# First 32 attention units reordered around two score maxima; value quantization shared out between ScalarE and VectorE

## The chip, the cores and the metric

One core of one Trainium2 chip runs the program. The metric is device time in microseconds from launch to end. A core has five engines with in-order instruction queues, which meet only through semaphores: TensorE (PE in the views, PEld its weight loads), VectorE (DVE), ScalarE (ACT), GpSimd (POOL) and SyncE (SP), which here only issues DMAs.

## What is computed

2048 rows of 256 features (32 sequences of 64) go through four residual layers:

```
x = x + linear_attention(layernorm(x), ctx)    # features by relu, 16 heads of 16
x = x + ffn_ternary(layernorm(x))              # rms norm, 8-bit activations, ternary weights, GELU
x = x + attention_quant(layernorm(x), ctx)     # softmax over all 2048 keys
x = x + experts(layernorm(x))                  # 4 experts, silu(gate) * up
```

The third layer is the one that matters here. Queries and keys are rounded to 8 bits for each head and row; values for each of the 256 columns over all rows, `v / s` with `s = max|v| / 127`, rounded and multiplied back. For each of the 16 heads and each tile of 128 query rows the scores against all 2048 keys go through an exponential less the row's maximum, are rounded to 0 to 255, and multiply the values. A tile and a head are a unit: 16 tiles by 16 heads, 256 units.

## The kernel before

Three blocks follow each other; at the end of a block every engine waits for all others. The first, `weights` (L172), loads and turns weights. The second, `front` (L297), runs the first two layers, the keys, values and queries of the third, for 8 groups of 256 rows in a software pipeline: a step handles keys, values and the first layer of group l, the ffn of group l-1 and the queries of group l-2, on every engine in an order written out by hand (`step`: PE L635, ACT L780, DVE L958, POOL L1128). The third, `attention_and_experts` (L1479), runs the 256 units and then the experts. Queries of group 6 and the ffn and queries of group 7, which the front's last step leaves open, are done inside the first 32 units.

**End of the front.** With the last group VectorE finds the largest value of each column (`largest_value` L937, `value_scales` L942). `value_integers` (L948) then makes, for each of the two chunks of 128 columns, one multiplication by the reciprocal that also adds the rounding constant, 128x2048 in place, and one subtraction to bf16. TensorE turns them into four PSUM banks (`values_turned` L613) and ScalarE copies the four banks to `v_int` (L844 to L848). VectorE goes on, behind `value_integers`, with `hidden_scale` (L918) for both tiles, `hidden_integers` (L932), the division of the linear attention (L1099 to L1108) and the second `hidden_integers` (L1110). SP transposes both hidden tiles by DMA after their `hidden_integers`, waits for GpSimd's memset of a part of `v1T` (L1187, itself behind the value integers), and issues six query loads (`load_queries` L274) for attention's first two tiles.

**A unit of attention.** TensorE makes the scores in two halves of 1024 keys (`scores` L1648), each in a pair of PSUM banks. VectorE copies a half to SBUF and takes its maximum in one instruction: the first half L1916, the second L1924, which continues from the first's maximum. GpSimd turns the maximum into the exponential's bias (L2032), ScalarE makes the exponential as 8-bit integers (L1986) into one of four buffers, SP transposes it by DMA (`turn` L1601), GpSimd widens the bytes to bf16 (L2041, 5 units behind) and TensorE multiplies them with the values (L1751, 8 units behind). Four score buffers are there: a unit's first maximum waits for the exponential of four units before.

**The order within a step k.** All engines run `step` (L1726, L1907, L1976, L2021) unit by unit. TensorE: first half of unit k, the step's other work, second half of unit k-1 (it waits for the second maximum of unit k-2), value product of unit k-8. VectorE: the step's other work, first maximum of unit k, second maximum of unit k-1. The other work is `rest(k)`, a table of steps for each engine: PE L1686, DVE L1825, ACT L1955, POOL L2005, SP L1608. The second halves have one pair of banks. The first halves have two (`home` L1545), but up to step `SINGLE` (29) the second pair, banks 4 and 5, belongs to the other work, so a unit's first half waits for the first maximum of the unit before:

```python
            return SA[0] if at.first() and at.k < SINGLE else SA[at.k % 2]
...
                    if at.first() and 0 < at.k < SINGLE:
                        pe.wait_ge(max_a, at.k)
                    elif at.at_least(2):
                        pe.wait_ge(max_a, at.unit() - 1)
```

VectorE's table: step 2 adds the second ffn product of group 6 and takes moments; 4 normalizes it (`normed` L1778); 5 adds the output product of group 7 and takes moments; 7 normalizes and multiplies by the gain (L1844); 8 scales (L1848 to L1855); 9 and 10 round; 10 to 13 take the queries of group 6: out of PSUM (L1794), scale (L1803), division (L1813), integers (L1821); 14 and 15 scale the hidden tiles; 17 and 18 round them (L1889); 22 and 24 add the second product of group 7 and normalize; 28 to 31 take the queries of group 7. TensorE's products of two tiles in one step are the second ffn product (`second` L1671, steps 0 and 20) and `row_product` (L1663, steps 3, 8 and 26); three of the four halves of the hidden product stand in step 12 and the last in 13, and ScalarE's four GELUs (L1968) in its step 9, with a table load on either side.

## Time and profile before

| what | value |
|---|---|
| median of 3 runs | 1027.99 us (1025.17 to 1028.59) |
| the profiled execution | 1023.44 us, span 1021.7 us |
| mean granted TensorE clock over the span | 0.869 of full speed |
| busy: VectorE, PE, ScalarE, GpSimd | 86%, 71%, 70%, 64% of the span |
| first 32 units (first maximum of unit 0 to that of unit 32) | 269.50 to 386.41 us |

The span runs from the first to the last instruction; the execution's time includes what lies around it. A timeline row gives the start and the duration; a following instruction on the same engine can start before the first has drained. An idle time stands in brackets with what ended it. PEclk is the granted TensorE clock as a share of 2.4 GHz, 0.50 being 1.2 GHz. Names such as `ps<-kT,v1T` are the tiles written and read; `s_` marks attention's own tiles, `f_` the front's; `early` and `late` are two large buffers that hold one thing after another.

### The profile page before, as it was taken

Reading aid. Unit: us, or ns where it says so; the run is one execution under the profiler, and the core shown is the slowest. Engines: PE = TensorE matmul, PEld = TensorE weight load, DVE = VectorE, ACT = ScalarE, POOL = GpSimd, SP = SyncE. Lnnn points to the kernel's source line nnn. Section 1 sums busy time; section 2 is a strip of 40 time slices with the busy share of each in tenths; the row PEclk is TensorE's granted clock in tenths of the full one; section 3 lists DMA queues with packets and bytes.
Section 4 is the critical chain, followed back from the end, with each engine's and each line's share of the span. In section 5 each row is a group of like instructions: output and inputs, shape, how many; then the busy total and the mean of one; then the engine's idle time right before and its main releaser. Section 6 shows DMA issues by size and latency. Waiting matters only on the chain.

```text
span 1021.7 us, 22135 instructions
## 1 busy us (share of the span) xinstructions
PE 729.4 (71%) x7479; PEld 452.0 (44%) x7573; DVE 880.3 (86%) x1638; ACT 718.4 (70%) x778; POOL 652.6 (64%) x637
## 2 busy tenths in 40 slices
PE   5888888896465767666666766666667667667897
PEld 4667777775332333233323323333333323334797
DVE  1868888889688999899999999999999999996433
ACT  3474555553457777889999899989989899896220
POOL 3323223333135778789889889889889889899100
PEclk9999999998666677689998798798897898898799
DMA  7312444432224548876565565565565565556311
GB/s 260 60 28 48 78 87 83 88 67 45 56 52 79 114 83 181 175 122 121 106 124 117 110 124 114 113 121 113 112 120 114 111 124 113 114 112 127 49 42 42
DMA packets 358536, 103.38 MB, mean 101 GB/s; under 512 B 345670, under 2 KB 356188, under 8 KB 358492
## 3 DMA queue, kind: packets, MB, share of 16 engines
q1 hardware_dynamic: 358288, 102.81, 50.9%
q8 instruction: 23, 0.38, 0.1%
q14 instruction: 21, 0.17, 0.0%
q10 hardware_dynamic: 204, 0.02, 0.0%
HBM read 13.39 MB, written 3.15 MB: 16 GB/s over the span
## 4 chain that ended last, share of the span: by engine, by line
issue 29%; DVE 27%; PE 8%; DMA 4%; POOL 2%; DVEq 1%; SPq 1%; ACT 1%; POOLq 0%; ACTq 0%
DVE s_score L1916 14%; DVE s_score L1924 10%; DMA v1T<-s_prob 4%; PE ps L1326 2%; PE ps L1651 2%; POOL s_pT L2041 2%; PE ps L1285 1%; PE ps L1336 1%; PE ps L1751 1%; PE ps L1675 1%; PE ps L1310 1%; ACT s_prob L1986 0%; DVE qT L1412 0%; DVE qT L1426 0%; DVEq L1914 0%
## 5 line engine op out<-in xcount | busy, mean ns | idle before, releaser
L1986 ACT ACTIVATE s_prob<-s_score,s_bias,sq_tile 128x2048 uint8<-128x2048 f32 x256 | 535.8, 2093 | 85.5 <-POOL s_bias L2032 74.1
L1651 PE MATMUL ps<-kT,v1T 128*128 128x512 bf16 x937 | 348.1, 452 | 228.3 <-DVE s_score L1924 180.8
L2041 POOL TENSOR_SCALAR s_pT<-v1T 128x2048 bf16<-128x2048 uint8 x256 | 486.8, 1902 | 25.0 <-DMA v1T<-s_prob 5.4
L1924 DVE TENSOR_SCALAR_CACHE_REDUCE s_score<-ps,s_smax 128x1024 f32<-128x1024 f32 x256 | 327.2, 1278 | 7.1 <-PE ps L1651 7.1
L1916 DVE TENSOR_SCALAR_CACHE_REDUCE s_score<-ps 128x1024 f32<-128x1024 f32 x256 | 311.8, 1218 | 18.0 <-PE ps L1651 9.8
L1651 PEld LDWEIGHTS ps<-kT,v1T 128*128 128x128 bf16 x1024 | 63.4, 100 | 371.5 <-DVE s_score L1924 332.5
L1751 PEld LDWEIGHTS ps<-x_all,s_pT 128*128 128x128 bf16 x4096 | 148.9, 100 | 91.8 <-issue 40.7
L1751 PE MATMUL ps<-x_all,s_pT 128*128 128x16 bf16 x4096 | 146.1, 172 | 5.6 <-POOL s_pT L2041 5.5
L2032 POOL TENSOR_SCALAR s_bias<-s_smax,sq_tile 128x1 f32<-128x1 f32 x256 | 69.8, 273 | 82.7 <-DVE s_score L1924 35.5
L1163 POOL TENSOR_SCALAR f_k<-f_k 128x512 bf16<-128x512 f32 x8 | 4.9, 617 | 76.8 <-DVE f_k L1045 76.8
L1986 ACT ACTIVATION_READ_ACCUMULATOR s_prob<-s_score,s_bias,sq_tile 128x1 f32 x256 | 47.8, 187 | 0.0
L513 PE MATMUL ps<-f_ctxT,early 128*128 128x256 f32 x128 | 33.3, 408 | 2.0 <-ACT f_ctxT L749 2.0
L1412 DVE TENSOR_TENSOR qT<-ps,qT 128x1024 f32<-128x1024 f32 (+1 forms) x4 | 4.9, 1224 | 32.8 <-PE ps L1285 25.2
L1466 POOL TENSOR_SCALAR s_veps<-s_mv 128x4 f32<-128x4 f32 x4 | 0.9, 230 | 50.1 <-DVE s_mv L1420 48.3
L1326 PE MATMUL ps<-qT,late 128*128 128x128 f32 x256 | 32.0, 288 | 0.8 <-ACT qT L1384 0.8
L1326 PEld LDWEIGHTS ps<-qT,late 128*128 128x128 f32 x256 | 31.9, 204 | 1.4 <-issue 1.1
L586 PEld LDWEIGHTS ps<-f_v,f_kp 128*128 128x128 f32 x256 | 30.8, 197 | 1.3 <-issue 0.3
L586 PE MATMUL ps<-f_v,f_kp 128*128 128x68 f32 x256 | 30.3, 278 | 0.0
L556 PE MATMUL ps<-early,f_ctxT 128*128 128x256 f32 x128 | 29.6, 384 | 0.0
L513 PEld LDWEIGHTS ps<-f_ctxT,early 128*128 128x128 f32 x128 | 25.5, 205 | 6.8 <-ACT f_ctxT L749 2.6
L1132 POOL TENSOR_SCALAR f_var_a<-f_mv 128x2 f32<-128x2 f32 x8 | 1.8, 224 | 39.3 <-DVE f_mv L864 39.3
L556 PEld LDWEIGHTS ps<-early,f_ctxT 128*128 128x128 f32 x128 | 23.7, 190 | 3.2
(203 smaller groups left out, 924.8 us busy)
## 6 DMA issues: line engine op xcount, KB each, us to landing
v1T<-qT SPq DMA_DIRECT2D x32, 128.0 KB, 2.9
v1T<-s_prob SPq DMA_TRANSPOSE x256, 3.1
ctx<-in_ctx SPq DMA_DIRECT2D x8, 256.0 KB, 3.4
qT<-in_L_ffn_w SPq DMA_DIRECT2D x2, 1024.0 KB, 6.8
late<-in_L_ffn_gate_up_proj SPq DMA_DIRECT2D x4, 512.0 KB, 6.2
out<-qT SPq DMA_DIRECT2D x4, 512.0 KB, 2.7
x_all<-in_x SPq DMA_DIRECT2D x1, 1792.0 KB, 12.0
x_kept<-x_all SPq DMA_DIRECT2D x4, 256.0 KB, 2.6
```

Source lines behind the costliest of these rows:

```text
L513: last = pe.matmul(dst[:, oc * GR:oc * GR + GR], w[:, c, oc * P:oc * P + P], src[:, c, :], start=(c == 0), stop=(c == KC - 1))
L556: last = pe.matmul(bank(VK[i])[:, n * D:n * D + D], ctxT[:, c, i * P:i * P + P], w[:, c, :], start=(c == 0), stop=(c == KC - 1))
L586: last = pe.matmul(bank((PAIR0, PAIR1)[i] + j // 4)[:, n * (j % 4):n * (j % 4) + n], kp[:, i, j * P:j * P + P], v2[:, i, j].rearrange("p b ...
L1285: last = pe.matmul(self.both(self.OUT)[:, D * i:D * i + D], self.oT[:, c, :].rearrange("p (r e) -> p e r", e=E)[:, i, :], self.keep["wp"][ ...
L1326: last = pe.matmul(self.both((self.GATE, self.UP)[part])[:, cols], self.keep["gu"][:, c, e, n:n + P], self.yT[:, c, e * P:e * P + P], star ...
L1651: last = pe.matmul(bank((home(at), SB)[half] + n), q_tile[:, at.slot(), at.head() // 2, at.head() % 2, :], keep["kT"][:, at.head() // 2, c ...
L1751: last = pe.matmul(bank(O_BANK + v.slot())[:, cols], pT[:, v.k % NV, n, :], keep["v_int"][:, n, cols], start=(n == 0), stop=(n == KB - 1))
L1916: dve.tensor_scalar(score[:, n, 0:HALF], both(home(at)), 1.0, None, ALU.mult, ALU.max, accum_out=smax[:, n, 0:1]).then_inc(max_a, 1)
L1924: dve.tensor_scalar(score[:, n, HALF:ROWS], both(SB), 1.0, smax[:, n, 0:1], ALU.mult, ALU.max, accum_out=smax[:, n, 1:2]).then_inc(max_b, 1)
L1986: act.activation(prob[:, at.k % NP, :], score[:, n, :], ACT.Exp, bias=bias[:, n:n + 1], scale=sq_tile[:, at.slot(), 0, at.head():at.head() ...
L2032: pool.tensor_scalar(bias[:, at.k % NS:at.k % NS + 1], smax[:, at.k % NS, 1:2], sq_tile[:, at.slot(), 1, at.head():at.head() + 1], LN_UNSI ...
L2041: pool.tensor_scalar(pT[:, v.k % NV, :, :].rearrange("p (w j) q -> p w j q", j=2), words[:, v.k % NW, :].bitcast(U8).rearrange("p (w q j) ...
```

## The change

VectorE's `rest(k)` moves behind the first maximum of the step, so between the two maxima. TensorE's two-tile products are split into a tile a step. The tables of steps of all five engines are shifted accordingly, group 7's query work on VectorE stands in step 31 alone, and the second home of the first halves begins with unit 33, after a wait at the end of TensorE's step 31. In the front, ScalarE multiplies the values by the reciprocal and adds the rounding constant, ahead of its first hidden rounding; VectorE does its first `hidden_scale` before the subtractions, which wait for ScalarE chunk by chunk; two of the four value copies move to the end of VectorE's last step.

```diff
-                pe.wait_ge(v_step, 3 * KC + 2)
+                pe.wait_ge(v_step, 2 * KC + 2)
...
                     values_out(l.n + 1)
+                if l.live and not follows(l):
+                    act.wait_ge(v_step, KC + 2)
+                    for c in range(KC):
+                        act.activation(v1T[:, c, :], v1T[:, c, :], ACT.Copy, scale=vrec[:, c:c + 1], bias=ROUND
+                                       ).then_inc(v_evac, 1)
...
                     act.wait_ge(x_stored, 16 * AWAY // TPG)
-                    for n in range(KB // NB):
+                    for n in (0, 1):
...
             def value_integers():
-                dve.wait_ge(v_step, KC + 2)
...
                 for c in range(KC):
-                    dve.tensor_scalar(v1T[:, c, :], v1T[:, c, :], vrec[:, c:c + 1], ROUND, ALU.mult, ALU.add
-                                      ).then_inc(v_step, 1)
-                for c in range(KC):
-                    dve.wait_ge(v_step, KC + 2 + c + 1)
+                    dve.wait_ge(v_evac, c + 1)
...
                                       ROUND, ROUND, ALU.add, ALU.subtract).then_inc(qn_made, 1)
-                if l.live and not follows(l):
-                    value_integers()
...
                     hidden_scale(a, 0)
+                if l.live and not follows(l):
+                    value_integers()
...
                     due(dve, hs_step, 4 * (TPG * a.n + TPG))
+                if l.live and not follows(l):
+                    dve.wait_ge(x_stored, 16 * AWAY // TPG)
+                    for n in (2, 3):
+                        dve.wait_ge(v_turned, n + 1)
+                        dve.tensor_copy(value_blocks(n), bank16(VT[n])).then_inc(v_step, 1)
...
                 if l.live and not follows(l):
-                    pool.wait_ge(v_step, 3 * KC + 2)
+                    pool.wait_ge(v_step, 2 * KC + 2)
...
         X_BANK, Y_BANK, Z_BANK = 4, 5, 7
-        SINGLE = 29
+        SINGLE = BODY
...
         z_turned, q_turned, h_turned = sem("z_turned"), sem("q_turned"), keep["h_turned"]
-        X2_SIX, R_SIX, X1_SEVEN, X2_SEVEN, R_SEVEN = TPG, 2 * TPG, 2 * TPG + 1, 3 * TPG + 1, 4 * TPG + 1
-        SECOND_MM, O_TURN, WO_MM, R_TURN, Q_MM, HIDDEN_MM, SECOND_MM7, R_TURN7, Q_MM7 = 1, 2, 3, 4, 5, 5, 10, 11, 12
+        X2_SIX, X1_SEVEN, R_SIX, X2_SEVEN, R_SEVEN = TPG, TPG + 1, 2 * TPG + 1, 3 * TPG + 1, 4 * TPG + 1
+        O_TURN, SECOND_MM, WO_MM, R_TURN, Q_MM, HIDDEN_MM, SECOND_MM7, R_TURN7, Q_MM7 = 1, 3, 5, 6, 8, 8, 14, 15, 17
...
-                if u == 6:
+                if u == 8:
...
                                            zq[:, :, :].rearrange("p i d -> p (i d)").bitcast(U16)).then_inc(z_turned, 16)
-                if u in (13, 14):
-                    i = u - 13
+                if u in (16, 17):
+                    i = u - 16
...
                                            ).then_inc(h_turned[i], 16)
-                if u in (10, 28):
-                    n = (10, 28).index(u)
+                if u in (12, 29):
+                    n = (12, 29).index(u)
...
-            def row_product(dst, src, w):
-
-                for i in range(TPG):
-                    for c in range(KC):
-                        last = pe.matmul(dst[:, i * D:i * D + D], src[:, c, i * P:i * P + P], w[:, c, :],
-                                         start=(c == 0), stop=(c == KC - 1))
+            def row_product(dst, src, w, i):
+
+                for c in range(KC):
+                    last = pe.matmul(dst[:, i * D:i * D + D], src[:, c, i * P:i * P + P], w[:, c, :],
+                                     start=(c == 0), stop=(c == KC - 1))
...
-            def second(dst):
-
-                for i in range(TPG):
-                    for c in range(FC):
-                        last = pe.matmul(dst[:, D * i:D * i + D], hqT[:, i, c, :], keep["w2T"][:, c, :],
-                                         start=(c == 0), stop=(c == FC - 1))
+            def second(dst, i):
+
+                for c in range(FC):
+                    last = pe.matmul(dst[:, D * i:D * i + D], hqT[:, i, c, :], keep["w2T"][:, c, :],
+                                     start=(c == 0), stop=(c == FC - 1))
...
                 if k == 0:
-                    for i in range(TPG):
-                        pe.wait_ge(keep["h_turned"][i], 16 * LAST)
-                    second(bank(Z_BANK))
-                if k == 1:
                     turn32(bank(X_BANK), y)
-                if k == 3:
+                if k in (1, 2):
+                    pe.wait_ge(h_turned[k - 1], 16 * LAST)
+                    second(bank(Z_BANK), k - 1)
+                if k in (3, 4):
                     pe.wait_ge(late_copied, O_COPY)
-                    row_product(bank(Y_BANK), yT, w0T[:, WO])
-                if k == 6:
+                    row_product(bank(Y_BANK), yT, w0T[:, WO], k - 3)
+                if k == 7:
...
                     turn32(bank(Z_BANK), r)
-                if k == 8:
+                if k in (9, 10):
                     pe.wait_ge(late_copied, R_COPY)
-                    row_product(bank(X_BANK), rT, keep["w1q"])
-                if k == 12:
+                    row_product(bank(X_BANK), rT, keep["w1q"], k - 9)
+                if k == 13:
...
                     hidden(bank(Z_BANK), 1, 0)
-                if k == 13:
+                if k == 14:
...
                     hidden(bank(X_BANK), 1, 1)
-                if k == 20:
-                    for i in range(TPG):
-                        pe.wait_ge(h_turned[i], 16 * G)
+                if k in (22, 23):
+                    pe.wait_ge(h_turned[k - 22], 16 * G)
                     pe.wait_ge(late_copied, GELU + 4)
-                    second(bank(Y_BANK))
-                if k == 24:
+                    second(bank(Y_BANK), k - 22)
+                if k == 27:
...
                     turn32(bank(X_BANK), r)
-                if k == 26:
+                if k in (29, 30):
...
                     pe.wait_ge(x_step, X2_SEVEN)
-                    row_product(bank(Y_BANK), rT, keep["w1q"])
+                    row_product(bank(Y_BANK), rT, keep["w1q"], k - 29)
...
                         pe.wait_ge(max_a, at.unit() - 1)
-                    if at.first() and at.k == SINGLE:
-                        pe.wait_ge(q_step, Q_INT + Q_OUT)
...
                     last.then_inc(pv_mm, 1)
+                if at.first() and at.k == SINGLE - 1:
+                    pe.wait_ge(max_a, SINGLE)
+                    pe.wait_ge(q_step, Q_INT + Q_OUT)
...
-                if k == 2:
+                if k == 4:
...
                     moments(LAST - 1, 1)
-                if k == 4:
+                if k == 6:
...
                     normed(r, LAST - 1, x_step)
+                    dve.wait_ge(x_step, X1_SEVEN)
+                    dve.nop(nofuse=True)
+                    moments(LAST, 2)
...
                                       group_rows(LAST), ALU.add).then_inc(x_step, 1)
-                    dve.wait_ge(x_step, X1_SEVEN)
-                    dve.nop(nofuse=True)
-                    moments(LAST, 2)
-                if k == 7:
+                if k == 8:
...
                                       ).then_inc(z_step, 1)
-                if k == 8:
+                if k == 9:
...
                                       ).then_inc(z_step, 1)
-                if k == 9:
+                if k == 10:
...
                                           ).then_inc(z_step, 1)
-                if k == 10:
...
                     dve.tensor_scalar(zq[:, :, :], zf[:, :, :], ROUND, None, ALU.subtract).then_inc(z_step, 1)
+                if k == 11:
                     queries_out(X_BANK, Q_MM)
-                if k == 11:
...
                     query_integers(1)
-                if k in (14, 15):
-                    i = k - 14
+                if k in (15, 16):
+                    i = k - 15
...
                                       ).then_inc(h_step, 1)
-                if k in (17, 18):
-                    i = k - 17
+                if k in (18, 19):
+                    i = k - 18
...
                     dve.tensor_scalar(hq[:, i, :], h[:, i, :], ROUND, None, ALU.subtract).then_inc(h_step, 1)
-                if k == 22:
+                if k == 24:
...
                     moments(LAST, 3)
-                if k == 24:
+                if k == 26:
...
                     normed(r, LAST, x_step)
-                if k == 28:
+                if k == 31:
                     queries_out(Y_BANK, Q_MM7)
-                if k == 29:
                     query_scale(LAST, 2)
-                if k == 30:
                     queries_divided(LAST, 2)
-                if k == 31:
...
             def step(at):
-                if at.first():
-                    rest(at.k)
...
                                       accum_out=smax[:, n, 0:1]).then_inc(max_a, 1)
+                if at.first():
+                    rest(at.k)
...
                     act.copy(yT[:, :, :].rearrange("p c r -> p (c r)"), bank(X_BANK)).then_inc(late_copied, 1)
-                if k in (4, 22):
-                    n = (4, 22).index(k)
+                if k in (6, 26):
+                    n = (6, 26).index(k)
...
                     act.copy(rT[:, :, :].rearrange("p c r -> p (c r)"), bank((Z_BANK, X_BANK)[n])).then_inc(late_copied, 1)
-                if k == 9:
+                if k == 10:
...
                                        ).then_inc(late_copied, 1)
-                if k in (12, 13):
-                    i = k - 12
+                if k in (14, 15):
+                    i = k - 14
...
-                if k == 1:
+                if k == 3:
                     inverse(1, 2, 1.0, LN_EPS)
-                if k == 3:
+                if k == 5:
                     inverse(2, 4, 1.0 + RMS_EPS, RMS_EPS * LN_EPS)
-                if k == 20:
+                if k == 23:
                     inverse(3, 7, 1.0, LN_EPS)
-                if k in (5, 24):
-                    n = (5, 24).index(k)
+                if k in (6, 27):
+                    n = (6, 27).index(k)
...
                     pool.nop(nofuse=True)

```

## Rows read from the trace of the kernel before

The columns of a timeline are the start and the duration in us, the engine, the line, the operation, tiles and shapes, and the number of instructions merged.

**Rows 1.** Busy time by stretch: PE, PEld, DVE, ACT, POOL, then PEclk, DMA, GB/s.

```profile
269.50:386.40 116.90, 75.92 (x576) 36.68 (x584) 103.27 (x182) 75.08 (x72) 63.42 (x63) 0.68 0.43 77
386.40:934.00 547.60, 366.82 (x4428) 169.58 (x4504) 540.43 (x929) 490.77 (x451) 485.97 (x450) 0.86 0.63 121
```

**Rows 2.** What VectorE waited for from 269 to 387 us: total, times, longest.

```profile
DVE s_score L1916 <- PE ps L1651: 9.8, 2, 7.3
DVE s_score L1924 <- PE ps L1651: 6.4, 5, 2.2
```

**Rows 3.** VectorE's timeline: start, duration, instruction, idle time before and releaser.

```profile
273.20 1.22 DVE L1916 TENSOR_SCALAR_CACHE_REDUCE s_score<-ps 128x1024 f32<-128x1024 f32 x1 [2.46 <-PE ps L1651]
274.35 1.28 DVE L1924 TENSOR_SCALAR_CACHE_REDUCE s_score<-ps,s_smax 128x1024 f32<-128x1024 f32 x1
283.29 1.28 DVE L1924 TENSOR_SCALAR_CACHE_REDUCE s_score<-ps,s_smax 128x1024 f32<-128x1024 f32 x1 [2.20 <-PE ps L1651]
325.24 1.22 DVE L1916 TENSOR_SCALAR_CACHE_REDUCE s_score<-ps 128x1024 f32<-128x1024 f32 x1 [3.76 <-ACT s_prob L1986]
349.20 1.28 DVE L1924 TENSOR_SCALAR_CACHE_REDUCE s_score<-ps,s_smax 128x1024 f32<-128x1024 f32 x1 [1.60 <-PE ps L1651]
```

**Rows 4.** VectorE's timeline: work of the front, then of the first 32 units.

```profile
180.65 0.17 DVE L1034 TENSOR_SCALAR f_ks<-f_kmax 128x32 f32<-128x32 f32 x1
236.48 0.69 DVE L1002 TENSOR_TENSOR f_z<-f_z,rows 128x512 f32<-128x512 f32 x1
...
295.33 2.29 DVE L1844 TENSOR_TENSOR early<-early,rows 128x512 f32<-128x512 f32 x1
300.60 1.79 DVE L1851 TENSOR_SCALAR s_t_zs<-s_t_zs 128x2 f32<-128x2 f32 x1
311.84 1.81 DVE L1803 TENSOR_SCALAR sq<-s_t_qmax 128x32 f32<-128x32 f32 x1
359.51 1.59 DVE L1780 TENSOR_SCALAR late<-x_all,s_t_mv,s_t_rstd 128x256 f32<-128x256 f32 x2
```

**Rows 5.** Timelines: a second maximum on VectorE, and GpSimd's widenings.

```profile
298.69 1.27 DVE L1924 TENSOR_SCALAR_CACHE_REDUCE s_score<-ps,s_smax 128x1024 f32<-128x1024 f32 x1
...
300.48 1.90 POOL L2041 TENSOR_SCALAR s_pT<-v1T 128x2048 bf16<-128x2048 uint8 x1
358.74 1.90 POOL L2041 TENSOR_SCALAR s_pT<-v1T 128x2048 bf16<-128x2048 uint8 x1
```

**Rows 6.** TensorE's timeline: a two-tile product at either clock, a score half.

```profile
279.24 3.58 PE L1667 MATMUL ps<-early 128*128 128x256 f32 x8
...
326.53 1.03 PE L1651 MATMUL ps<-kT,v1T 128*128 128x512 bf16 x2 [4.82 <-DVE s_score L1916]
...
366.17 1.89 PE L1667 MATMUL ps<-w1q,early 128*128 128x256 f32 x8
```

**Rows 7.** Stretches at the start of attention, columns as in rows 1.

```profile
268.80:272.20 3.40, 3.37 (x15) 2.21 (x15) 1.23 (x2) 0.00 (x0) 0.00 (x0) 0.50 0.00 0
272.20:279.00 6.80, 3.24 (x17) 1.34 (x15) 5.59 (x13) 4.05 (x4) 1.17 (x3) 0.98 0.00 0
```

**Rows 8.** ScalarE's timeline behind the GELUs.

```profile
322.93 2.09 ACT L1986 ACTIVATE s_prob<-s_score,s_bias,sq_tile 128x2048 uint8<-128x2048 f32 x1
```

**Rows 9.** Timelines of ScalarE, VectorE, GpSimd and SP at the front's end.

```profile
251.38 0.81 ACT L738 COPY f_kv<-ps 64x272 f32<-64x272 f32 x2 [0.98 <-PE ps L586]
258.06 1.15 ACT L764 ACTIVATE late<-late,hs 128x1024 f32<-128x1024 f32 x1 [5.87 <-DVE hs L928]
...
254.16 2.35 DVE L956 TENSOR_SCALAR f_kp<-v1T 128x2048 bf16<-128x2048 f32 x2
261.48 0.68 DVE L935 TENSOR_SCALAR late<-late 128x1024 bf16<-128x1024 f32 x1
...
256.57 1.80 POOL L1187 MEMSET v1T<- 128x2048 f32 x1 [6.48 <-DVE f_kp L956]
...
267.12 0.65 SPq L280 DMA_DIRECT2D sq_tile<-sq  x1
```

## The prediction

> **What bounds the kernel now.** I read the stretches first. Attention's first 32 units take 116.90 us, 3.65 us a unit; the following 224 take 547.60 us, 2.44 us a unit, and there VectorE is busy 540.43 us, so it is the bound [rows 1]. In the first 32 units it is busy 103.27 of 116.90 us and the granted clock averages 0.68: that is the stage the change rebuilds. The waits of VectorE name its idle time there: 9.8 us before first maxima, of which 7.3 is the gap between the two stages (so 2.5 inside), 6.4 before second maxima, and one of 3.8 for ScalarE's exponentials, **12.6 us** in all [rows 2, 3]. The timeline places them: 2.46 us in step 1 and 2.20 in step 3, behind the two-tile products of steps 0 and 3; 3.76 in step 13, behind the GELUs; 1.60 in step 20, behind the second product there [rows 3]; and 2.6 in smaller pieces, all before second maxima, behind other products. The reader should see the cause: with one home for the first half of the scores, a unit cannot start before the last first maximum, and VectorE does a step's other work ahead of that maximum, while TensorE waits for it.
>
> A second loss does not show as idle. The gain multiplication takes 2.29 us where its twin of the front takes 0.69; a clamp of 2 columns 1.79 where even 32 columns take 0.17 there; two query scales of 32 columns 1.81 each (one row stands for both); two normalizations, 512 columns like the gain's twin, 1.59 [rows 4]. Each began while GpSimd's widening ran (300.48 to 302.38 around the clamp at 300.60, [rows 5]) and ended after it. The surplus is 1.60 + 1.62 + 2 x 1.64 + 0.90 = **7.4 us**. Maxima, which read PSUM, show none of it.
>
> **The change, part by part.** *Slot between the maxima.* The same instructions run, later by one maximum, so TensorE gets a unit's first half out before the step's other work begins, and that work covers the products. Of the idle time:
> - Start: 2.46 + 2.20 = 4.7 us now. A product of two tiles takes 3.58 us at the low clock (1.2 GHz, cold below), 1.89 at the high one (2.4 GHz, warm) [rows 6]; one tile is half, 0.9 to 1.8 us. With two score halves of about 0.8 (a cold pair's 1.03 us less its overlap with the next) a unit needs 3.4 us cold, 1.0 more than VectorE's 2.4, over four units; warm it needs under 2. So 0.9 (unit 1's wait for the first half alone) to 4.3 us stays. The clock was 0.50 while TensorE worked without a gap from 268.80 to 272.20, and 0.98 right after [rows 7]; spread products keep it as gapless, so I take 2.0.
> - GELUs: 3.76 us now. The chain stays: behind the last GELU the table returns, the exponential takes 2.09 us until 325.02, and only then is a score buffer free and the maximum at 325.24 begins [rows 3, 8]. The last hidden product now stands in step 14, behind that unit's first half; from the end of the maximum of unit 12 I get 10.8 us cold and 9.8 warm until that of unit 14, against 7.7 of VectorE's work there (one first and two second maxima, 3.6; query division and integers with their waits for GpSimd, below, 4.1): 2.1 to 3.1, I take 2.6.
> - Late products (steps 22, 23, 29, 30): 1.60 us now; cold, four units lack 0.5 each (3.4 us and the unit's value product against some 3), warm none: I take 1.0.
> - The smaller pieces, 2.6 us: the moved order covers them, 0; at worst the 2.0 just named stands for them too.
>
> Idle falls from 12.6 to 5.6: **-7.0 us**, between -3.2 (all cold: 4.3 + 3.1 + 2.0 stay) and -9.6 (all warm: 0.9 + 2.1 stay).
>
> *The price of the slot.* GpSimd's widening, behind its bias, follows a second maximum's end (299.96) by 0.52 us and lasts 1.90, so ends 2.42 after that maximum [rows 5]. Work put right behind a second maximum got in ahead of it (integers, roundings); work put behind the next first maximum, 1.15 us long from 273.20 to 274.35 [rows 3], starts inside the widening and waits its remaining 1.27 us, if it is SBUF to SBUF. That is steps 10, 13, 18, 19 and 26 in full (6.4); 12 behind a reciprocal 1.0; 9 behind a reduction about 0.8; 8 up to 1.3: 9.5 us against 7.4, **+2.1 us**. Steps 4, 5, 11 and 24 read PSUM or reduce first and wait for nothing; 31 does the whole query chain in one go with PSUM first. Bounds: none waits, -7.4; each of these eight waits a whole 1.90, 15.2, +7.8. I take the middle since the normalization at 359.51, begun 0.77 us into a widening, grew by 0.90, not by 1.9 [rows 4, 5]. The Trainium skill, SBUF - State Buffer, section Who interferes with whom, speaks against this slot: whoever of VectorE (two-port mode, or two SBUF inputs) and GpSimd starts first holds the shared ports for its whole instruction, the other fully blocks. By it the sum would be the same +2.1 only if the widening starts when I say. The 1.59 us row agrees with it.
>
> *Values divided on ScalarE.* The front ends with SP: the second hidden transposition needs the subtraction at 261.48 (ends 262.17), then six query loads issue until 267.77 [rows 9], 5.6 us after that subtraction, and the block ends. ScalarE is free at 252.19. Two divisions of 2048 columns cost 2.09 (an exponential of that size, [rows 8]) to 2.30 (twice the 1.15 of 1024 columns, [rows 9]) each; I take 2.15, nearest the row of the same size: both done by 256.5. VectorE does the first hidden scale meanwhile; behind the new wait queue its subtractions (2.35 for two), the second hidden scale, roundings and attention's division. The last subtraction ends at 257.7 instead of 256.5, but one hidden scale, about 1.6 us by the spacing of the two, is already done: the second hidden subtraction would end near 261.7; GpSimd's memset of 1.80 us, which moves along to 257.7, can hold the first one up by 0.2: **-0.3 us**, between -0.5 and +0.1. By the Trainium skill, ScalarE: Activation LUTs, about 280 ns + 0.833 ns a column, an estimate would be 1.99 us a division and -0.5. On ScalarE, roundings and two copies queue behind the new wait, and all are done by 262.5.
>
> *Two value copies on VectorE.* Nothing: they come last there, cost between half and all of a maximum's 1.22 us each, which reads as many columns from PSUM (I take all), and end by 265.1; SP's queue until 267.77 hides them. Without that cover VectorE would end the front 2.5 us after the hidden subtraction.
>
> *Moved steps on the queues.* SP's five transposition issues (1.2 to 1.3 us each) go from units 6, 10, 13, 14, 28 to 8, 12, 16, 17, 29, behind which the probabilities' transposes of that unit wait. Their sources now stand ready when those exponentials do (z before was waited for from unit 6 until step 10). GpSimd's three inverse pairs and two additions move two or so steps with their inputs; ScalarE's copies likewise. TensorE's new wait after step 31 (unit 31's maximum, queries read) precedes only unit 32's first half, which VectorE needs some 3 us later. All cost nothing, covered by one unit's length; if that cover goes, the next exponential is late and shows as VectorE waiting for ScalarE.
>
> *Sum:* -7.0 + 2.1 - 0.3 = **-5.2 us**. The profiled execution took 1023.44 us around a span of 1021.7, 4.6 below the median 1027.99; it becomes 1018.2, and on the scale of the median **1022.8**. What the stage gains reaches the end, since the 224 units behind are VectorE's.
>
> **Rivals.**
> 1. *TensorE stays at the low clock.* For it: the stage's mean of 0.68 lies nearer 0.5 than 1 [rows 1]; against: it rose after the gapless stretch [rows 7]. Idle falls only 3.2: -3.2 + 2.1 - 0.3 = -1.4, 1026.6: no measurable change.
> 2. *Slower: the widening starts only as the first maximum ends.* If the bias runs 0.6 us later (behind the additions and inverses that share GpSimd), every SBUF-to-SBUF step from 8 to 31, ten with 6 and 31, loses a whole 1.90: 19.0 - 7.4 = +11.6, with -7.0 and -0.3 +4.3: 1032.3. It decides from a start 1.15 us after the second maximum instead of 0.52. Against: 0.52 is what the row shows [rows 5].
> 3. *No collisions.* Steps grow longer, GpSimd finishes first; the price is 2 us instead of 9.5: -7.0 - 5.4 - 0.3 = -12.7, 1015.3. Against: eight steps meet the same 2.42 us.
> 4. *The change doesn't do what it says:* the idle moves to ScalarE, whose exponentials fall behind in the GELU stretch and stall VectorE later; only the front's 0.3 stays: 1027.7.
>
> **How the numbers follow.** A measurement of this kernel tells 0.3%, 3.1 us, from no change. Forecast 0.50 (its own range -9.5 to -3.1: 1018.5 to 1024.9), rival 1 0.27, rival 2 0.10, rival 3 0.07, rival 4 0.06. Faster 0.57, same 0.33, slower 0.10. The range, 1018.5 to 1029.0, takes in the forecast's bounds and the unchanged cases with the scatter of the runs above 1027.99; it leaves out rivals 2 and 3, 0.17.
>
> **What would show it.** First maxima of units 0 to 32 spread over 111 to 113 us instead of 116.9; VectorE's idle near 5.6 us with none over 1 us but the GELU one; roundings, query integers and normalizations grown by about 1.3 us each, the two clamps and query scales back near 0.2 to 1; the hidden subtraction a few tenths earlier against the value scale. Wrong if the longest idle is still a product's, if these steps show no growth or 1.9, or if the 224 units after take other than 547.6.

## The result

The changed kernel takes 1017.44 us, the median of 7 runs (1014.43 to 1022.49); the kernel before, on the same chip, 1026.12 us (7 runs, 1023.64 to 1028.59). The ratio is 0.9916 with a 95% interval of 0.9893 to 0.9940: faster by some 8.6 us, between 6 and 11. A later batch ran the changed kernel once more and gave 0.9930 (0.990 to 0.996), some 7.2 us. The profiled execution took 1015.24 us around a span of 1013.5 us.

**Stretches and waits.** The first fence is the view of busy time by stretch of the changed kernel: first maximum of unit 0 to that of unit 32, the 224 units behind, two stretches at the start of attention, and one of the front's end. Columns as in [rows 1].

```profile
267.46:378.49 111.03, 71.30 (x576) 34.32 (x584) 105.33 (x182) 75.28 (x72) 60.54 (x63) 0.73 0.46 83
378.49:926.00 547.51, 364.84 (x4433) 169.11 (x4504) 540.48 (x929) 490.73 (x449) 486.14 (x450) 0.86 0.64 121
267.46:273.46 6.00, 5.44 (x28) 3.01 (x26) 4.16 (x7) 1.87 (x2) 0.23 (x1) 0.71 0.00 0
273.46:279.46 6.00, 4.57 (x20) 2.25 (x18) 6.00 (x12) 5.62 (x5) 0.56 (x3) 1.00 0.26 50
246.00:252.00 6.00, 5.99 (x94) 5.80 (x93) 5.79 (x11) 3.57 (x6) 2.66 (x3) 0.91 0.51 99
```

The first 32 units take 111.03 us against 116.90, the rest 547.51 against 547.60 [rows 1]: the gain lies in the rebuilt stage. VectorE is busy 2.06 us longer there and stands idle 5.70 us instead of 13.63 (length less busy time, small gaps included): 7.93 less idle, 2.06 more work, 5.87 in all. The granted clock rose from 0.68 to 0.73 only; at the start it is 0.71, then 1.00. What VectorE waited for, from 267 to 379 us (total, times, longest), beside [rows 2]:

```profile
DVE s_score L1913 <- PE ps L1657: 7.3, 2, 6.1
DVE s_score L1913 <- ACT s_prob L1985: 2.7, 1, 2.7
DVE s_score L1923 <- PE ps L1657: 0.7, 1, 0.7
```

Of the 7.3 us, 6.1 is the gap between the stages. Next come rows of VectorE's timeline of the changed kernel, to be read beside [rows 3, 4].

```profile
269.82 1.23 DVE L1913 TENSOR_SCALAR_CACHE_REDUCE s_score<-ps 128x1024 f32<-128x1024 f32 x1 [1.13 <-PE ps L1657]
271.76 1.28 DVE L1923 TENSOR_SCALAR_CACHE_REDUCE s_score<-ps,s_smax 128x1024 f32<-128x1024 f32 x1 [0.71 <-PE ps L1657]
...
293.23 2.34 DVE L1847 TENSOR_TENSOR early<-early,rows 128x512 f32<-128x512 f32 x1
...
298.55 0.65 DVE L1854 TENSOR_SCALAR s_t_zs<-s_t_zs 128x2 f32<-128x2 f32 x1
...
301.78 1.75 DVE L1863 TENSOR_SCALAR early<-early,s_t_zs 128x256 f32<-128x256 f32 x2
...
310.41 1.11 DVE L1813 TENSOR_SCALAR sq<-sq 128x32 f32<-128x32 f32 x1
...
314.51 2.15 DVE L1824 TENSOR_SCALAR late<-late 128x1536 bf16<-128x1536 f32 x1
...
320.58 1.22 DVE L1913 TENSOR_SCALAR_CACHE_REDUCE s_score<-ps 128x1024 f32<-128x1024 f32 x1 [2.73 <-ACT s_prob L1985]
...
334.53 1.91 DVE L1891 TENSOR_SCALAR late<-late 128x1024 bf16<-128x1024 f32 x1
...
359.73 1.19 DVE L1783 TENSOR_SCALAR late<-x_all,s_t_mv,s_t_rstd 128x256 f32<-128x256 f32 x2
...
374.21 1.02 DVE L1806 TENSOR_SCALAR sq<-s_t_qmax 128x32 f32<-128x32 f32 x1
```

Three idle pieces are left, 4.57 us: two at the start and the GELUs'. Behind the late products VectorE does not wait at all. The rows without a bracket are the price of the slot: work that takes longer than it needs. On GpSimd's timeline the widening follows its bias:

```profile
300.87 0.26 POOL L2031 TENSOR_SCALAR s_bias<-s_smax,sq_tile 128x1 f32<-128x1 f32 x1 [1.70 <-issue]
301.22 1.90 POOL L2040 TENSOR_SCALAR s_pT<-v1T 128x2048 bf16<-128x2048 uint8 x1
```

The second maximum ahead of it ends at 300.71, so the widening starts 0.51 us after (0.52 before). The scaling of step 10 at 301.78 begins 0.56 us into that widening (which ends at 303.12) and ends 0.41 us after it. Where nothing catches them, the same instructions take 0.69 (the gain, by its twin in the front [rows 4]) and, in the experiments below, 0.17, 0.61, 0.12, 0.96, 0.69 (and again 0.69, for the second rounding, whose 1.88 us is not shown), 0.73 and 0.18 us. So the growth is 1.65 + 0.48 + 1.14 + 0.99 + 1.19 + 1.22 + 1.19 + 0.46 + 0.84 = 9.2 us.

**The front's end**, timelines of ScalarE, VectorE and SP of the changed kernel, beside [rows 9]:

```profile
249.92 0.80 ACT L738 COPY f_kv<-ps 64x272 f32<-64x272 f32 x2 [0.99 <-PE ps L586]
250.75 3.90 ACT L836 ACTIVATE v1T<-v1T,f_vrec 128x2048 f32<-128x2048 f32 x2
...
247.49 0.17 DVE L951 RECIPROCAL f_vrec<-sv 128x2 f32<-128x2 f32 x1
252.85 1.23 DVE L957 TENSOR_SCALAR f_kp<-v1T 128x2048 bf16<-128x2048 f32 x1 [0.81 <-ACT v1T L836]
259.43 0.69 DVE L940 TENSOR_SCALAR late<-late 128x1024 bf16<-128x1024 f32 x1
260.03 1.28 DVE L1117 COPY x_all<-ps 128x1024 bf16<-128x1024 bf16 x2
...
265.07 0.64 SPq L280 DMA_DIRECT2D sq_tile<-sq  x1
```

The two divisions take 3.90 us on ScalarE, 1.95 each. From the reciprocal of the value scale to the end of the second hidden subtraction it is 12.63 us (before: 248.93 to 262.17, 13.24), to the first maximum 19.97 (before 20.57): 0.60 us gained. The reciprocal itself stood at 248.93 before and at 247.49 here, 1.44 us that the change has no part in: over the 13 profiled executions of this study it stood anywhere from 245.16 to 253.50, in no order of the edits. From the reciprocal to the end of the span the profiled execution took 772.8 us before and 766.0 us here, so 6.8 us of its gain lie behind it, close to the 5.9 of the stage and the 0.6 of the front.

### The profile page after: what moved, and what is told of

It reads as the page before. It is cut to its first block, busy times and chain, and to the rows that moved or that the text cites. A ratio compares the mean times of both kernels' runs of the same rounds, so it can differ in the third digit from the quotient of the medians.

```text
span 1013.5 us, 22141 instructions
## 1 busy us (share of the span) xinstructions
PE 721.3 (71%) x7484; PEld 448.2 (44%) x7573; DVE 881.6 (87%) x1638; ACT 720.4 (71%) x778; POOL 649.7 (64%) x637
## 4 chain that ended last, share of the span: by engine, by line
DVE 31%; issue 28%; PE 7%; DMA 3%; POOL 2%; DVEq 1%; ACT 1%; SPq 1%; POOLq 0%; ACTq 0%
DVE s_score L1913 17%; DVE s_score L1923 11%; DMA v1T<-s_prob 3%; PE ps L1332 2%; POOL s_pT L2040 2%; PE ps L1657 1%; PE ps L1291 1%; PE ps L1342 1%; PE ps L1751 1%; ACT s_prob L1985 1%; PE ps L1316 1%; DVE qT L1418 0%; DVE qT L1432 0%; DVEq L1911 0%; SPq L1611 0%
## 5 line engine op out<-in xcount | busy, mean ns | idle before, releaser
L2031 POOL TENSOR_SCALAR s_bias<-s_smax,sq_tile 128x1 f32<-128x1 f32 x256 | 67.7, 265 | 81.8 <-DVE s_score L1923 33.2
```

The costliest lines, as they stand in the source:

```text
L2031: pool.tensor_scalar(bias[:, at.k % NS:at.k % NS + 1], smax[:, at.k % NS, 1:2], sq_tile[:, at.slot(), 1, at.head():at.head() + 1], LN_UNSI ...
```

## The experiments

"Stage" is the length from the first maximum of unit 0 to that of unit 32, "front" that from the value scale's reciprocal to unit 0's first maximum. Both were read the same way in every profile. Four profiles with the changed attention gave stages of 111.03 to 111.60 us, two with the attention of before 116.91 and 117.55, so a difference of less than some 0.6 us of stage is not told apart; the timing of the whole kernel resolves some 2 to 3 us.

### Taking the change apart

**The change again, attention's part alone, the front's part alone.** The first is the changed kernel once more. The second joins the front of before to the new attention, the third the new front to the attention of before; the cut lies between the two stages of the program.

> The whole change again, to size it. Theory A (front 0.6 us + first 32 units 5.9 us, the rest of the first comparison is scatter of the start-up): 6.5 us faster, ratio 0.9937; value scale to first maximum 19.97 us, first 32 units 111.0 us. Theory B (the change also gains some 2 us outside these stages): 8.5 us or more, ratio below 0.992, with a stage outside that is shorter again.

> The front of before, attention of the changed kernel. Theory A: value scale to first maximum as before, 20.57 us; first 32 units 111.0 us; 5.9 us faster, ratio 0.9943. Rival (the stage gains because the front hands over another state of clock or queues): first 32 units above 112.5 us.

> The front of the changed kernel, attention of before. Theory A: value scale to first maximum 20.0 us instead of 20.57, first 32 units 116.9 us, 0.6 us faster, ratio 0.9994, within the scatter. Rival (the front is worth 2 us or more, by ScalarE's division or by the copies): 2 us faster, ratio 0.998, with value scale to first maximum below 19 us.

Measured: 1020.31 us, 0.9930 (0.990 to 0.996); 1020.79 us, 0.9944 (0.9924 to 0.9964); 1027.35 us, 0.9998 (0.9973 to 1.0024). Stages 111.22, 111.60 and 117.55 us; fronts 22.41, 22.66 and 22.42. So attention carries it: 5.95 to 6.33 us of stage; the front's part gives 0.25 us here. A gain elsewhere does not show: from the reciprocal to the end of the span it is 775.4 us with the front alone and 769.1 in the repeat, 6.3 us less. All three fronts are 2 us longer than in the first two profiles. The reason shows in the stretch from 246 to 252 us, here of the repeat, with VectorE's row behind it (its timeline):

```profile
246.00:252.00 6.00, 5.85 (x25) 4.94 (x25) 5.86 (x8) 1.80 (x4) 4.84 (x5) 0.50 0.37 73
```

```profile
257.73 1.23 DVE L957 TENSOR_SCALAR f_kp<-v1T 128x2048 bf16<-128x2048 f32 x1 [3.26 <-ACT v1T L836]
```

The granted clock is 0.50 there (1.2 GHz), against 0.91 in the first profile of the change and 0.79 in that of before. TensorE's key-value products take 6.93 us instead of 4.5, ScalarE's copies of them wait, and the divisions now stand behind those copies in ScalarE's order: VectorE waits 3.26 us for them instead of 0.81. The front's part is worth 0.25 us at the low clock and 0.60 at the higher, each from one profile of the old front.

**Copies back on ScalarE.** All four value copies on ScalarE, as before the change.

```
-                    for n in (0, 1):
+                    for n in range(KB // NB):
...
-                    for n in (2, 3):
-                        dve.wait_ge(v_turned, n + 1)
-                        dve.tensor_copy(value_blocks(n), bank16(VT[n])).then_inc(v_step, 1)
```

> The changed kernel with all four value copies on ScalarE again. Theory A (SP's query loads end the front, so the copies cost nothing on either engine): ScalarE's four copies take 3.8 us instead of 1.9 for two, VectorE ends 1.3 us sooner, and from the value scale to the first maximum it is still 22.2 to 22.4 us (or 20.0 if TensorE's granted clock is high from 246 to 252 us, as in the first profile), ratio 0.993 as for the changed kernel. Rival (the copies end the front): 1.9 us later, 24.2 us, ratio 0.995.

Measured: 1020.11 us, 0.993 (0.9908 to 0.9952); the front takes 22.41 us, four copies 3.73 us on ScalarE. They cost nothing on either engine: in the first profile of the change VectorE's copies are done by 261.3 us, while SP issues query loads until 265.7.

**Slot undone; split undone.** One kernel moves the other work ahead of the first maximum again, the other puts both tiles of a product into one step again.

```
+                if at.first():
+                    rest(at.k)
                 if at.exists():
...
-                if at.first():
-                    rest(at.k)
```

```
-                if k in (1, 2):
-                    pe.wait_ge(h_turned[k - 1], 16 * LAST)
-                    second(bank(Z_BANK), k - 1)
+                if k == 2:
+                    for i in range(TPG):
+                        pe.wait_ge(h_turned[i], 16 * LAST)
+                        second(bank(Z_BANK), i)
...
```

(and so for the products of steps 3 and 4, 9 and 10, 22 and 23, 29 and 30)

> The changed kernel with the other work of each of the first 32 units put back ahead of the first maximum; the products stay a tile a unit, at their new steps. Theory A (the slot does most: TensorE waits for the first maximum, so whatever stands ahead of it costs twice): VectorE's idle time in the stage goes back to 7 to 10 us from 4.7, the grown SBUF-to-SBUF steps shrink by some 4 to 5 us in exchange, the first 32 units take 112 to 114.5 us against 111.2, ratio to the kernel before 0.995 to 0.998. Theory B (a tile a unit does it all, the slot nothing): idle stays near 4.7 us, the steps that the widening caught (12, 18, 19, 26) are free, 107 to 108 us, ratio 0.990. Theory C (the split does nothing): the stage takes the 117 us of before, ratio 1.000.

> The changed kernel with both tiles of a product in one step again (the later of the two), the slot between the maxima kept. Theory A (with the slot, a two-tile product of 3.6 us cold outlasts a unit's 2.4 us of VectorE plus the slot's work in the early steps only): idle grows by 1 to 3 us, at units 3 and 5 above all, first 32 units 112 to 114 us, ratio 0.995 to 0.997. Theory B (the slot alone does it): idle stays within 0.5 us of the changed kernel's 4.7, 111.2 us, ratio 0.993. Theory C (the split alone does it): idle back at 10 us or more, 116 us or more, ratio 0.999.

Measured: slot undone 1022.03 us, 0.9959 (0.9937 to 0.9982), stage 113.80; split undone 1023.25 us, 0.9955 (0.994 to 0.9971), stage 112.90. From the 117.55 of the run with the front alone, the split alone is worth 3.75 us of stage, the slot alone 4.65, both 6.33: they overlap, and neither theory that gave all to one of them held. (Both kernels keep the shifted tables of steps, whose own part was not tried by itself.) VectorE's timelines, first with the slot undone, then with the split undone, say which stalls each removes:

```profile
276.35 1.28 DVE L1923 TENSOR_SCALAR_CACHE_REDUCE s_score<-ps,s_smax 128x1024 f32<-128x1024 f32 x1 [1.11 <-PE ps L1657]
...
326.20 1.23 DVE L1915 TENSOR_SCALAR_CACHE_REDUCE s_score<-ps 128x1024 f32<-128x1024 f32 x1 [4.28 <-ACT s_prob L1985]
```

```profile
283.39 1.28 DVE L1928 TENSOR_SCALAR_CACHE_REDUCE s_score<-ps,s_smax 128x1024 f32<-128x1024 f32 x1 [2.27 <-PE ps L1657]
...
329.47 1.22 DVE L1918 TENSOR_SCALAR_CACHE_REDUCE s_score<-ps 128x1024 f32<-128x1024 f32 x1 [2.29 <-ACT s_prob L1990]
```

The split takes away the stall at the start (2.27 us with two tiles in a step, as 2.20 in [rows 3]); the slot shortens the one behind the GELUs (4.28 without it, 2.18 to 2.73 with it) and takes away most of the small ones.

### The price of the slot

**Rest of steps 12, 18, 19 and 26 behind the second maximum.** The same instructions, a maximum later.

```
-                if at.first():
+                if at.first() and at.k not in (12, 18, 19, 26):
                     rest(at.k)
...
+                if at.first() and at.k in (12, 18, 19, 26):
+                    rest(at.k)
```

> The changed kernel with VectorE's other work of steps 12, 18, 19 and 26 behind the second maximum instead of between the two. If the 9.2 us of growth there is GpSimd holding the shared ports and decided by who starts first, these four steps lose their growth (1.0 + 1.2 + 1.2 + 0.5 = 3.9 us) since they start ahead of the widening: first 32 units 107.2 us, 10.4 us faster than before, ratio 0.990. If the growth is a property of the place in another way (the buffers, or the later maximum), it stays and the stage stays at 111 us or more.

Measured: 1016.77 us, 0.9915 (0.9886 to 0.9944); stage 109.32 us against 111.22 of the repeat. Timelines of VectorE and GpSimd:

```profile
321.13 1.23 DVE L1913 TENSOR_SCALAR_CACHE_REDUCE s_score<-ps 128x1024 f32<-128x1024 f32 x1 [3.37 <-ACT s_prob L1987]
...
336.29 0.70 DVE L1891 TENSOR_SCALAR late<-late 128x1024 bf16<-128x1024 f32 x1
...
359.58 0.73 DVE L1783 TENSOR_SCALAR late<-x_all,s_t_mv,s_t_rstd 128x256 f32<-128x256 f32 x2
...
336.54 0.58 POOL L2033 TENSOR_SCALAR s_bias<-s_smax,sq_tile 128x1 f32<-128x1 f32 x1
```

The rounding is back at 0.70 us from 1.91, the normalization at 0.73 from 1.19. Now VectorE is first and GpSimd's bias waits, 0.58 us instead of 0.26. VectorE's busy time falls by 4.48 us, but idle time grows by 2.58: the wait behind the GELUs goes from 2.18 in the repeat to 3.37, the one at the start from 1.00 to 1.33, which the edit does not touch, and that behind the first late product from 0.29 to 0.43. A new one of 0.92 us stands behind the turning of group 7's rows in step 27: TensorE waits 0.82 us there for the normalization that left the slot of step 26, as it waited in the kernel before, where VectorE lost 0.92 us at the same place. The stage missed the forecast of 107.2 us by 2.1, mostly that idle time.

**Step 10, and step 13, behind the second maximum too.** Each adds one number to the two tuples above.

> As the run with the rest of steps 12, 18, 19 and 26 behind the second maximum (109.3 us for the first 32 units, ratio 0.9915), with step 10 there too. Its two instructions (0.6 and 0.4 us unhindered) begin 0.5 us ahead of the widening. Theory A (whoever starts first blocks the other): the first is back at 0.6 us instead of 1.74, the second starts as the widening does and is caught for up to 1.9 us: between -1.1 and +0.6 us, 108.2 to 109.9 us. Rival (the wait depends on the step's own size, not on when it starts): the first stays at 1.74, 109.3 us.

> As the run with the rest of steps 12, 18, 19 and 26 behind the second maximum (109.3 us, idle for ScalarE's exponential 3.4 us), with step 13's query integers there too. Theory A (ahead of unit 14 the chain of GELUs, table and exponential ends last, so what VectorE saves there comes back as idle time): the integers shrink from 1.51 to 0.96 us and the wait for ScalarE grows by about as much, to 3.9 us; 109.3 us, ratio unchanged at 0.9915. Rival (VectorE's time counts there too): the wait stays 3.4 us and the stage takes 108.7 us.

Measured: with 10, 1018.76 us, 0.9909 (0.9886 to 0.9932), stage 107.75; with 13, 1018.57 us, 0.992 (0.989 to 0.9951), stage 108.50. VectorE's timeline with 10 first:

```profile
309.82 0.61 DVE L1863 TENSOR_SCALAR early<-early,s_t_zs 128x256 f32<-128x256 f32 x2
310.47 0.43 DVE L1866 TENSOR_SCALAR early<-early 128x512 bf16<-128x512 f32 x1
```

```profile
320.57 0.96 DVE L1824 TENSOR_SCALAR late<-late 128x1536 bf16<-128x1536 f32 x1
...
324.94 1.23 DVE L1913 TENSOR_SCALAR_CACHE_REDUCE s_score<-ps 128x1024 f32<-128x1024 f32 x1 [3.41 <-ACT s_prob L1987]
```

With 10, both instructions run free. The stage falls by 1.57 us, more than theory A's 1.1 at best, but 0.5 of it is a shorter wait at the start (0.82 instead of 1.33 us), which the edit does not touch; 1.05 is left, as theory A has it.

With 13, the integers shrink by 0.55 us, the wait for ScalarE stays at 3.4 and the stage falls by 0.82. That looks like the rival, and is not. The chain behind that wait ended 0.63 us sooner: the last GELU ends 49.21 us after the stage's start without step 13 moved and 48.58 here. TensorE's hidden products of step 13 began 0.26 us sooner, behind a wait at the start of 1.09 instead of 1.33 us, and ran 0.38 us shorter, at a granted clock of 0.73 instead of 0.61. TensorE's timelines, without step 13 moved and with it:

```profile
312.72 2.37 PE L1686 MATMUL ps<-w,early 128*128 128x512 bf16 x6
...
316.90 1.99 PE L1686 MATMUL ps<-w,early 128*128 128x512 bf16 x6
```

These products precede the integers, so the edit can't have shortened them. The maximum behind the wait moved up by the chain's 0.63 us, and another 0.18 us is a shorter wait behind the first late product; together that is the whole gain. For the 0.55 us saved nothing is left: theory A stands, and without the chance of the clock the wait would have grown.

**Widening left out.** One element a partition instead of 2048 for units 2 to 26.

```
+                    wide = pT[:, v.k % NV, :, :].rearrange("p (w j) q -> p w j q", j=2)
+                    packed = words[:, v.k % NW, :].bitcast(U8).rearrange("p (w q j) -> p w j q", w=8, j=2)
+                    if v.first() and v.k >= NV:
+                        wide, packed = wide[:, 0:1, 0, 0:1], packed[:, 0:1, 0, 0:1]
+                    pool.tensor_scalar(wide, packed, 1.0, 0.0, ALU.mult, ALU.add).then_inc(widened, 1)
```

> The changed kernel; GpSimd's widenings of units 2 to 26 write two bytes' worth, one element a partition, instead of 2048, so the values of those units are averaged with probabilities left over from two units earlier: that part of the computation is left out. Order, waits and all of VectorE's work stay. Theory A (the growth of VectorE's SBUF-to-SBUF work in the slot is the widening, nothing else): the eight grown kinds of steps are at 0.2 to 0.7 us (query integers 0.96), VectorE's busy time in the first 32 units falls by 9 us from 105.4, idle time grows by 0 to 3 us (ScalarE's chain and late products lose cover), the stage takes 102 to 105 us, ratio 0.986 to 0.989. Rival (they are slow for another reason, their place behind a PSUM reduction or their semaphores): they keep 1 to 2.3 us each and the stage stays at 111 us, ratio 0.993.

Measured: 1014.88 us, 0.9874 (0.9839 to 0.9909), stage 104.91 us, VectorE busy 97.91 of it. Timelines of VectorE and GpSimd:

```profile
300.74 2.29 DVE L1847 TENSOR_TENSOR early<-early,rows 128x512 f32<-128x512 f32 x1
...
308.76 0.61 DVE L1863 TENSOR_SCALAR early<-early,s_t_zs 128x256 f32<-128x256 f32 x2
...
339.49 0.69 DVE L1891 TENSOR_SCALAR late<-late 128x1024 bf16<-128x1024 f32 x1
...
300.59 1.90 POOL L2044 TENSOR_SCALAR s_pT<-v1T 128x2048 bf16<-128x2048 uint8 x1
...
304.74 0.19 POOL L2044 TENSOR_SCALAR s_pT<-v1T 128x1 bf16<-128x1 uint8 x1
```

Every grown row is back at its free time except the gain multiplication (three of them are shown), and that one meets the last whole widening, unit 1's, begun 0.15 us ahead of it: 300.59 + 1.90 = 302.49, and the gain ends at 303.03, 0.54 us later. So the exception follows the rule too: its growth, 1.60 us, is the rest of that widening (1.75) less some 0.15. VectorE's busy time fell by 7.55 us from the repeat's 105.46; the 9.2 of the sum above less the gain's 1.65 is 7.5. Idle time grew by 1.2.

**All of these together.** Steps 10, 12, 13, 18, 19 and 26 behind the second maximum, and of step 8 the gain alone.

```
                 if at.first() and at.k in (10, 12, 13, 18, 19, 26):
                     rest(at.k)
+                if at.first() and at.k == 8:
+                    gain()
```

> The run with steps 10, 12, 18, 19 and 26 behind the second maximum (107.75 us for the first 32 units), with step 13's query integers there too (0.55 us by their own run) and of step 8 the gain multiplication alone (2.34 us caught, 0.69 free). Theory A (only the start beside a running widening costs): the gain is back at 0.7 us, the stage takes 105.3 to 105.8 us, ratio to the kernel before 0.988. Rival (the gain is caught by the next widening, or what it saves comes back as idle time): 107 us or more, ratio 0.990.

Measured: 1017.7 us, 0.9913 (0.9882 to 0.9943); stage 106.65 us, between the two theories. The gain takes 1.21 us, not 0.69 (timelines of GpSimd and VectorE):

```profile
292.24 1.90 POOL L2046 TENSOR_SCALAR s_pT<-v1T 128x2048 bf16<-128x2048 uint8 x1
...
293.46 1.21 DVE L1905 TENSOR_TENSOR early<-early,rows 128x512 f32<-128x512 f32 x1
```

The widening before it still runs until 294.14, since the addition of rows on GpSimd has made it late; and waits for score halves come back (0.98, 0.72 and 0.92 us, where the repeat had one of 0.29): 0.72 behind the first late product, 0.92 behind step 27 as above. VectorE is busy 7.6 us less in the stage. Theory A also counted 0.55 us for step 13, which gave nothing by its own run. By its stage this kernel beats the changed one by 4.6 us and that of before by 10; the timing of the whole kernel (1017.7 us here, 1020.31 for the changed kernel in another batch, with intervals that overlap) points the same way but can't tell the two apart.

## Why the prediction was right and where it was wrong

- **The time.** 1022.8 was forecast and 1017.44 measured, below the lower end of 1018.5. Two steps failed. The first is a term of the sum, "Late products: I take 1.0", where nothing was left (next point); with the front's 0.3 it makes the gain in the traces 6.5 us (5.9 in the stage, 0.6 in the front), not 5.2. That alone would have given 1021.5, inside the range. The second is the lower end of the range: 1018.5 is the median 1027.99 of three runs less 9.5 us, with scatter taken in above and none below. Seven runs beside the change have a median of 1026.12 for the kernel before, 1.9 us less, and the part ahead of the value scale, which no edit touches, differs by 8 us among the 13 profiles. So that the median fell below the range is in good part chance; the later batch's 0.9930 lies nearer to the forecast of 0.9949. The 9.5 itself is not worked out: the bounds named (-9.6 of idle time, +2.1, -0.5) make -8.0.
- **Idle time, -7.0 forecast, -8.0 by the named waits** (12.6 to 4.57). Start: 2.0 forecast, 1.84 measured. GELUs: 2.6 forecast, 2.73 (2.18 in the repeat). The smaller pieces: 0, as forecast. The failed term is "Late products: I take 1.0", which was set halfway between "cold, four units lack 0.5 each" and "warm none": 0 was left (0.29 in the repeat). TensorE was at the high clock there: 0.90 from 345.56 to 347.90 us, 1.00 from 347.90 to 350.00 and from 365.90 to 370.00. TensorE's timeline of the changed kernel, then, of the run with the slot undone, TensorE's first late product and the maximum that waits for it:

```profile
346.21 1.04 PE L1679 MATMUL ps<-w,late 128*128 128x256 bf16 x8
366.18 1.03 PE L1672 MATMUL ps<-w1q,early 128*128 128x256 f32 x4
...
349.51 1.80 PE L1679 MATMUL ps<-w,late 128*128 128x256 bf16 x8
...
351.78 1.28 DVE L1923 TENSOR_SCALAR_CACHE_REDUCE s_score<-ps,s_smax 128x1024 f32<-128x1024 f32 x1 [0.79 <-PE ps L1657]
```

In every run with a tile a step VectorE waits behind the first late product for about the product's length less 1.0 us: 0 at 1.04 us, 0.29 at 1.30, 0.43 at 1.44, 0.72 at 1.72, 0.79 at 1.80, whether the other work stands in the slot or not. So it was the granted clock, not cover by the slot, that decided this term; the other three late products took 1.02 to 1.14 us in all these runs.
- **The price, +2.1 forecast, +2.06 by VectorE's busy time (9.2 less 7.4, 1.8, by the grown rows).** The mechanism holds: the rest of the widening is waited for, no more, and who starts first decides. The Trainium skill, SBUF — State Buffer, section Who interferes with whom, has the same rule: whoever of the two issues first gets the shared ports for its whole instruction, and the other is blocked. The trace agrees: the grown rows end behind the widening they met, and GpSimd's bias of 0.58 us behind a rounding shows the rule from the other side. That the sum came out so well is partly luck, as three steps were sized wrong and nearly cancel: step 26 grew by 0.46 instead of 1.27, since the attention output ahead of it lets it begin only 1.18 us into the widening (at 359.73, the widening at 358.55); step 31, forecast free, by 0.84, since its scale begins 0.91 us into one (374.21, 373.30); and step 8, "up to 1.3", by 1.65, since GpSimd's addition of rows made its widening late (293.13, 1.75 us after the second maximum), so that the gain, at 293.23, met nearly all of it.
- **Front, -0.3.** -0.60 in the first pair of profiles, just outside the step's own -0.5 to +0.1, and -0.25 at the low clock, inside it. The division took 1.95 us where 2.15 was taken. The estimate from the Trainium skill, ScalarE: Activation LUTs, section What ACT_TABLE_LOAD costs, was 1.99 us a division, nearer than the row chosen; through the prediction's own chain it makes -0.6 us, not the -0.5 written there.
- **Copies and moved queue steps at nothing:** held for the copies (their own experiment). Of the queue steps no row shows a loss, and the 224 units keep their 547.5 us; they were not tried one by one.
- **Rivals.** A TensorE that stays cold: the stage's clock hardly rose (0.68 to 0.70 to 0.73), yet idle fell by 8 us; so a TensorE that is cold for much of the stage did not undo the gain, though its clock at single places moved waits by tenths. The widening that starts only with the first maximum's end: the rows show it 0.5 us after the second maximum, as before, but for step 8's. No collisions: 9.2 us of them, so that the measured time lies between the forecast and this rival's 1015.3 says nothing for it. Idle time moved to ScalarE: its one wait fell from 3.76 to 2.73.

## What to carry to other kernels

Where an engine makes a score buffer free for TensorE, do that first and put the engine's other work behind it, and split what stands ahead of the next product: each alone gave some 4 us here, both 6.3. Then look where the moved work lands against GpSimd: here SBUF-to-SBUF work of VectorE that started inside a GpSimd widening waited for its end, and the same work put right behind the maximum that releases GpSimd ran free, unless an earlier widening was late. And what is saved may come back as a wait for another engine: count the idle time again after each step, and look at what the granted clock did to the products in it before crediting an edit.

## What the runs showed that was not expected

- One column escapes: in the run with steps 12, 18, 19 and 26 moved, a clamp of 128x1 inside a widening (324.38 to 326.28) took 0.15 us, below; a clamp of 128x2 waits out the widening's end, 0.65 us at 298.55 above.

```profile
325.90 0.15 DVE L1882 TENSOR_SCALAR hs<-hs 128x1 f32<-128x1 f32 x1
```

- The front's end takes some 2 us longer at the low clock. In the 8 us behind the reciprocal the granted clock was 0.90 in the first two profiles (fronts of 20.6 and 20.0 us) and 0.50 in the other eleven (21.6 to 22.7). Among the ten of these with the new front the length follows the key-value products, 6.93 us long in each: they began 2.1 us ahead of the reciprocal where the front took 22.4 us, 2.3 where it took 22.2, 2.8 to 3.0 where it took 21.6 to 21.8. What made them begin sooner was not looked for.
